# A pairwise-interaction tower: first tile turned two duos at a time, other squares computed transposed, later tiles in an evenly mixed order

## What was changed

The number of units of each kind, the work of each unit and the number of matmuls in it stay. Rows are waited for in gathers of two duos, and in tile 0 they are also turned two duos at a time, in eight turns. Two squares of four by four duos (four units each) change kind: (8..11) x (12..15) was across and is now upright, (0..3) x (8..11) was upright and is now across. Tiles 0 to 2 take the units in `READY_ORDER`, tiles 3 to 7 in `EVEN_ORDER`. The parts between the units get other places.

```diff
-UNITS = [upright((12, 13, 3), (14, 15, 1)),
-         across(12, 8), upright((8, 9, 3), (10, 11, 1)), across(13, 8), upright((13, 14, 2), (9, 10, 2)),
-         across(14, 8), across(15, 8),
-         upright((4, 8, 4)), across(12, 4), upright((5, 8, 4)), across(13, 4), upright((6, 8, 4)),
-         across(14, 4), upright((7, 8, 4)), across(15, 4), upright((4, 5, 3), (6, 7, 1)),
-         upright((0, 4, 4)), across(12, 0), upright((1, 4, 4)), upright((2, 4, 4)), across(13, 0),
-         upright((3, 4, 4)), upright((0, 8, 4)), across(14, 0), upright((1, 8, 4)), upright((2, 8, 4)),
-         across(15, 0), upright((3, 8, 4)), upright((0, 1, 3), (2, 3, 1)), upright((5, 6, 2), (1, 2, 2)), WITHIN]
+UNITS = [upright((12, 13, 3), (14, 15, 1)), upright((11, 12, 4)), upright((10, 12, 4)), upright((9, 12, 4)),
+         upright((13, 14, 2), (9, 10, 2)), upright((8, 12, 4)), upright((8, 9, 3), (10, 11, 1)),
+         upright((7, 8, 4)), upright((6, 8, 4)), upright((5, 8, 4)), across(12, 4), upright((4, 8, 4)), across(13, 4),
+         upright((4, 5, 3), (6, 7, 1)), across(14, 4), across(15, 4),
+         upright((3, 4, 4)), across(8, 0), upright((2, 4, 4)), across(9, 0), upright((1, 4, 4)), across(10, 0),
+         upright((0, 4, 4)), across(11, 0), upright((5, 6, 2), (1, 2, 2)), across(12, 0), across(13, 0),
+         upright((0, 1, 3), (2, 3, 1)), across(14, 0), across(15, 0), WITHIN]
+READY_ORDER = [0, 1, 2, 3, 4, 5, 6, 7, 8, 9, 10, 11, 12, 13, 14, 15,
+               16, 18, 17, 19, 20, 21, 23, 25, 22, 26, 28, 29, 24, 27, 30]
+EVEN_ORDER = [0, 10, 1, 12, 2, 3, 14, 4, 15, 5, 17, 6, 7, 19, 8, 21, 9, 11, 23, 13, 25, 16, 26, 18, 28, 20, 29, 22,
+              24, 27, 30]
+ORDERS = [READY_ORDER] * 3 + [EVEN_ORDER] * (TILES - 3)
...
+def turn_duos(t):
+    return GATHER_DUOS if t == 0 else 4
+
+def turn_waited_for(t, p):
+    return (DUOS - 1 - min(lowest_duo(u) for u in ORDERS[t][:p + 1])) // turn_duos(t)
...
-K_CHUNK_AFTER = {3: 0, 5: 1}
+K_CHUNK_AFTER = {2: 0, 3: 1, 5: 3}
...
     if t == 0:
-        for r, u in ((1, 1), (2, 7), (3, 16)):
-            parts[u].append(("x", 0, r))
+        for r in range(1, DUOS // turn_duos(t)):
+            parts[max(p for p in range(UPT) if turn_waited_for(t, p) < r or p == 0) + (r > 1)].append(("x", 0, r))
+    elif t < 3:
+        parts[5].append(("x", t, 2))
+        parts[14].append(("x", t, 3))
     else:
+        parts[6].append(("x", t, 3))
+    if t:
         parts[4].append(("h", t - 1))
-        parts[5].append(("x", t, 2))
-        parts[13].append(("x", t, 3))
-    for n, u in enumerate((9, 18, 30)):
-        parts[u] += [("fold", t, 2 * n), ("fold", t, 2 * n + 1)]
-    parts[30].append(("z", t))
-    if t < LAST:
-        parts[26].append(("x", t + 1, 0))
-        parts[30].append(("x", t + 1, 1))
+    for r, p in enumerate((26, 30) if t < 2 else (18, 24, 29) if t < LAST else ()):
+        parts[p].append(("x", t + 1, r))
+    for n, p in enumerate([p for p in range(UPT) if ORDERS[t][p] in ACROSS][3::4]):
+        parts[p + 3] += [("fold", t, 2 * n), ("fold", t, 2 * n + 1)]
+        if n == 2:
+            parts[p + 3].append(("z", t))
...
             def transpose_x(t, r):
-                gathers_in(pe, t, r)
-                for n in range(BATCH_DUOS):
-                    a = DUOS - BATCH_DUOS * (r + 1) + n
+                duos = turn_duos(t)
+                for batch in range(r * duos // GATHER_DUOS, (r + 1) * duos // GATHER_DUOS):
+                    gathers_in(pe, t, batch)
+                for n in range(duos):
+                    a = DUOS - duos * (r + 1) + n
```

More of the change, by code:

```diff
@@ L20 @@
 T_SLOTS = 6
-BATCH_DUOS = 4
-BATCHES = DUOS // BATCH_DUOS
-BATCH_GATHERS = 2 * BATCH_DUOS
+GATHER_DUOS = 2
+GATHERS = DUOS // GATHER_DUOS
 def pair_of(i, j):
@@ L63, with sums_in_order, lowest_duo, first_of_turn @@
 APT, SPT = len(ACROSS), len(SUMMED)
-FIRST_UNIT = [0, 1, 7, 16]
 GROUPS = APT // 2
+READY_ORDER = [0, 1, 2, 3, 4, 5, 6, 7, 8, 9, 10, 11, 12, 13, 14, 15,
[3 more added lines that the diff above has]
+ORDERS = [READY_ORDER] * 3 + [EVEN_ORDER] * (TILES - 3)
+for order in ORDERS:
+    assert sorted(order) == list(range(UPT)) and [u for u in order if u in ACROSS] == ACROSS
+def sums_in_order(t):
+    return [u for u in ORDERS[t] if u in SUMMED]
+def lowest_duo(u):
+    kind, what = UNITS[u]
+    return 0 if kind == "within" else what[1] if kind == "across" else min(run[0] for run in what)
+def turn_duos(t):
+    return GATHER_DUOS if t == 0 else 4
+def turn_waited_for(t, p):
+    return (DUOS - 1 - min(lowest_duo(u) for u in ORDERS[t][:p + 1])) // turn_duos(t)
+def first_of_turn(t, p):
+    return p == 0 or turn_waited_for(t, p) > turn_waited_for(t, p - 1)
 def places(u):
@@ L107, in hin_rows @@
     column = 0
-    for u in SUMMED:
+    for u in sums_in_order(LAST):
         for _, _, i, j, _ in places(u):
@@ L115, in hin_rows, with first_of_chunk @@
     return rows
+SUM_AT = {u: r * UNIT_PAIRS for r, u in enumerate(sums_in_order(LAST))}
 K_CHUNKS = [1, 2, 4, 4, 5, 8, 7]
-K_CHUNK_AFTER = {3: 0, 5: 1}
+K_CHUNK_AFTER = {2: 0, 3: 1, 5: 3}
 assert sum(K_CHUNKS) == UPT
 K_CHUNK_OF = [c for c, n in enumerate(K_CHUNKS) for _ in range(n)]
+def first_of_chunk(p):
+    chunks = [K_CHUNK_OF[u] for u in ORDERS[0][:p + 1]]
+    return p == 0 or max(chunks) > max(chunks[:-1])
 ACT_PAIRS_OF_TILE = 166
-ACT_PAIRS = [(r + 1) * ACT_PAIRS_OF_TILE // SPT - r * ACT_PAIRS_OF_TILE // SPT for r in range(SPT)]
+ACT_PAIRS = {u: (r + 1) * ACT_PAIRS_OF_TILE // SPT - r * ACT_PAIRS_OF_TILE // SPT for r, u in enumerate(SUMMED)}
@@ L125 @@
 EVACUATED_AHEAD = 2
 def parts_of(t):
-    parts = {u: [] for u in range(UPT + 1)}
+    parts = {p: [] for p in range(UPT)}
     if t == 0:
-        for r, u in ((1, 1), (2, 7), (3, 16)):
-            parts[u].append(("x", 0, r))
-    else:
+        for r in range(1, DUOS // turn_duos(t)):
[3 more added lines that the diff above has]
+        parts[14].append(("x", t, 3))
+    else:
+        parts[6].append(("x", t, 3))
@@ L146, in parts_of @@
     m = t // 2 - 1
     if t in (2, 4):
-        for n, u in enumerate((7, 15, 21, 24)):
-            parts[u].append(("l1", m, n))
+        for n, p in enumerate((8, 11, 15, 21) if t == 2 else (8, 13, 16, 26)):
+            parts[p].append(("l1", m, n))
     elif t in (3, 5):
-        for n, u in enumerate((7, 15)):
-            parts[u].append(("l2", m, n))
-        parts[21].append(("l3", m))
+        for n, p in enumerate((8, 14)):
+            parts[p].append(("l2", m, n))
+        parts[16].append(("l3", m))
@@ L154, in parts_of @@
     elif t == 6:
[L155 to L158, removed]
+        for n, p in enumerate((8, 10, 13, 16)):
+            parts[p].append(("l1", m, n))
+        for n, p in enumerate((22, 26)):
+            parts[p].append(("l2", m, n))
         parts[28].append(("l3", m))
     elif t == 7:
-        parts[7].append(("s1", 0))
-        parts[12].append(("s1", 1))
+        parts[8].append(("s1", 0))
@@ L163, in parts_of @@
+        parts[13].append(("s1", 1))
         parts[16].append(("s2", 0))
-        parts[21].append(("s3", 0))
+        parts[19].append(("s3", 0))
     return parts
@@ L169 @@
 TAIL = [("turn", 0), ("s2", 1), ("s3", 1)]
-BANK_USES = [("x", 0, 0)] + [part for t in range(TILES) for u in range(UPT) for part in PARTS[t][u]
+BANK_USES = [("x", 0, 0)] + [part for t in range(TILES) for p in range(UPT) for part in PARTS[t][p]
                              if part[0] not in ("fold", "z")] + TAIL
@@ L225, in tower_kernel @@
         ids_in = sem("ids_in")
-        gathered = [[sem(f"gathered{s}_{r}") for r in range(BATCHES)] for s in range(X_SLOTS)]
+        gathered = [[sem(f"gathered{s}_{r}") for r in range(GATHERS)] for s in range(X_SLOTS)]
         y_ready = sem("y_ready")
@@ L250, in gathers_in @@
         def gathers_in(eng, t, r):
-            eng.wait_ge(gathered[t % X_SLOTS][r], (t // X_SLOTS + 1) * 16 * BATCH_GATHERS)
+            eng.wait_ge(gathered[t % X_SLOTS][r], (t // X_SLOTS + 1) * 16 * 2 * GATHER_DUOS)
         def filled(part):
@@ L272, in _ @@
                 u += n
-            gathers_in(sp, 0, 2)
+            gathers_in(sp, 0, 5)
             sp.dma_start(w1[:, :, :], W1.rearrange("p (k n) -> p k n", k=BLOCKS)).then_inc(weights_in, 16)
@@ L308, in _ @@
                         bass.IndirectOffsetOnAxis(ap=ids_sb[:, t, f:f + 1], axis=0)).then_inc(
-                            gathered[t % X_SLOTS][n // BATCH_GATHERS], 16)
+                            gathered[t % X_SLOTS][n // (2 * GATHER_DUOS)], 16)
         @block.tensor
@@ L321, in transpose_x, with make_y @@
                 return last
[L323 to L328, removed]
+            def make_y(t, p):
+                unit, u = t * UPT + p, ORDERS[t][p]
+                if first_of_turn(t, p):
+                    xt_in(pe, t, turn_waited_for(t, p))
+                if t == 0 and first_of_chunk(p):
                     pe.wait_ge(k_in[K_CHUNK_OF[u]], 16)
@@ L361, in fold @@
             def fold(t, g):
```

(67 more changed lines are left out.)

## The computation

```python
e = stack([tbl_f[ids[:, f]] for f in range(32)], axis=1)        # 1024 x 32 x 64
z = sum(e, axis=-1)                                             # 1024 x 32
II, JJ = triu_indices(32, k=1)                                  # 496 pairs
outer = einsum('bpd,pde,bpe->bp', e[:, II], kernels, e[:, JJ])  # 1024 x 496
h = concatenate([z, outer, dense_ctx], axis=1)
h = maximum(h @ W_top1 + b_top1, 0)                             # 512
h = maximum(h @ W_top2 + b_top2, 0)                             # 256
y = h @ W_top3
```

## Baseline

| | |
|---|---|
| time, median of 3 runs | 463.25 us (463.16 to 463.81) |
| the profiled execution: its own time, its span | 463.78 us, 462.0 us |
| PE busy | 397.7 us, 86% |
| DVE busy | 372.4 us, 81% |
| ACT busy | 359.1 us, 78% |
| POOL busy | 242.4 us, 52% |
| chain that ended last | PE 54%, ACT 17%, DVE 12%, issue 9%, POOL 5%, DMA 2% |
| first and last copy of `acc` (one for each tile) begin at | 79.0 us, 440.9 us |

### Its profile

One profiled execution on the slowest core, in us unless ns is written; L12 is line 12 of the kernel. 1 busy time (PEld: TensorE's weight loads), 2 busy tenths in 40 slices (PEclk: granted clock), 3 DMA queues, 4 the chain that ended last, 5 costly groups with the idle time before them and its releaser, 6 DMA issues.

```text
span 462.0 us, 11759 instructions
## 1 busy us (share of the span) xinstructions
PE 397.7 (86%) x3920; PEld 269.1 (58%) x3920; DVE 372.4 (81%) x460; ACT 359.1 (78%) x2748; POOL 242.4 (52%) x262
## 2 busy tenths in 40 slices
PE   0276799898989999899989999999989999899882
PEld 0164445664467666665666666665666667676462
DVE  0145889999987988899888988899897877879940
ACT  1044879979995889879995889879995789958980
POOL 5777777777777777777777775777100000000000
PEclk9998999999989999999989999999999999999997
DMA  5687111111111111112411111113200000000000
GB/s 184 233 312 243 27 29 27 28 28 30 28 29 27 29 27 28 28 31 24 33 26 30 27 28 22 29 29 24 13 3 2 2 0 4 0 2 2 2 1 2
DMA packets 13261, 19.33 MB, mean 42 GB/s; under 512 B 7952, under 2 KB 7952, under 8 KB 12432
## 3 DMA queue, kind: packets, MB, share of 16 engines
q0 software_dynamic: 8192, 8.40, 11.3%
q1 hardware_dynamic: 5008, 10.17, 6.3%
HBM read 18.55 MB, written 0.00 MB: 40 GB/s over the span
## 4 chain that ended last, share of the span: by engine, by line
PE 54%; ACT 17%; DVE 12%; issue 9%; POOL 5%; DMA 2%; DVEq 0%
PE y L350 18%; ACT prod L573 15%; PE y L338 11%; PE acc L370 8%; PE bank L389 7%; DVE prod L546 5%; POOL x L306 5%; DVE prod_t L525 4%; PE bank L397 3%; PE bank L319 3%; DVE h_in L506 3%; PE acc L381 1%; DMA x<-in_tbl_dram,ids_sb 1%; ACT xt L589 1%; DMA ids_sb<-in_ids_dram 1%
## 5 line engine op out<-in xcount | busy, mean ns | idle before, releaser
L573 ACT ACTIVATE prod<-prod 128x64 f32<-128x64 f32 x1328 | 318.3, 243 | 43.3 <-DVE prod L546 40.9
L306 POOL DMA_INDIRECT x<-in_tbl_dram,ids_sb x256 | 241.7, 944 | 82.5 <-issue 77.1
L573 ACT ACTIVATION_READ_ACCUMULATOR prod<-prod 128x1 f32 x1328 | 251.2, 189 | 0.1
L546 DVE TENSOR_TENSOR prod<-y,x 128x1024 f32<-128x1024 f32 (+2 forms) x192 | 175.5, 951 | 47.6 <-PE y L350 35.9
L350 PE MATMUL y<-k_sb,xt 64*128 64x512 f32 (+4 forms) x1024 | 173.0, 461 | 12.3 <-DVE prod L546 5.0
L525 DVE TENSOR_TENSOR prod_t<-y,xt 128x1024 f32<-128x1024 f32 x96 | 116.8, 1217 | 13.6 <-PE y L338 13.4
L338 PEld LDWEIGHTS y<-xt,k_sb 64*128 64x128 f32 x1536 | 99.9, 194 | 43.9 <-issue 18.5
L350 PEld LDWEIGHTS y<-k_sb,xt 64*128 64x128 f32 x1024 | 80.1, 192 | 61.5 <-issue 27.2
L338 PE MATMUL y<-xt,k_sb 64*128 64x128 f32 x1536 | 107.6, 283 | 9.6 <-DVE prod L546 7.2
L506 DVE TENSOR_REDUCE h_in<-prod 128x7 f32<-128x448 f32 (+1 forms) x152 | 94.7, 628 | 0.0
L370 PE MATMUL acc<-prod_t,picks 128*32 128x256 f32 x768 | 47.4, 386 | 0.0
(11 more groups left out here) (33 smaller groups left out, 47.7 us busy)
## 6 DMA issues: line engine op xcount, KB each, us to landing
x<-in_tbl_dram,ids_sb POOLq DMA_INDIRECT x256, 2.5
k_sb<-in_L_rec_kernels_dram SPq DMA_DIRECT2D x2, 1024.0 KB, 5.7
k_sb<-in_L_rec_kernels_dram SPq DMA_DIRECT2D x1, 2048.0 KB, 7.8
k_sb<-in_L_rec_kernels_dram SPq DMA_DIRECT2D x1, 1792.0 KB, 12.4
k_sb<-in_L_rec_kernels_dram SPq DMA_DIRECT2D x1, 1280.0 KB, 8.1
w<-in_W_top_dram SPq DMA_DIRECT2D x1, 1280.0 KB
k_sb<-in_L_rec_kernels_dram SPq DMA_DIRECT2D x1, 512.0 KB, 4.2
w<-in_W_top_dram SPq DMA_DIRECT2D x1, 512.0 KB
```

The source lines that it names most:

```text
L306: nc.gpsimd.indirect_dma_start(x[:, t % X_SLOTS, f * DIM:(f + 1) * DIM], None, tables[f], bass.IndirectOffsetOnAxis(ap=ids_sb[:, t, f:f + ...
L546: done = nc.vector.tensor_tensor(made[:, :, cols], from_y[:, :, cols], both.to_broadcast([128, 2, count * DIM]), ALU.mult)
L573: done = nc.scalar.activation(cols, cols, ACT.Copy, accum_out=h_in[:, t % 2, at:at + 1])
```

## Measured

Run time went up by 3.6%.

The changed kernel takes 479.52 us (median of 5 runs) against 463.16 us before: a ratio of 1.036, 95% interval 1.033 to 1.040. It is 16.4 us slower. (463.16 us is the median of five runs of the kernel before; the prediction started from 463.25 us, the median of three.) The medians are over all runs, while the ratios leave out executions in a slower state, in which the granted clock was lower, as one of 488.98 us among these five. The profiled execution took 481.19 us, its span is 478.9 us.

What follows compares the result with a forecast made beforehand. Tile 0 was taken to wait for rows, later tiles to be bound by PE, not tightly. 463.25 - 3 (start) - 7 (tiles 3 to 7) + 2.5 (tiles 1 and 2) = 455.7 us; predicted 455.5, range 449.5 to 461.5 us.

Steps and rivals of the forecast that it cites:

- Start, forecast 3 us less: Tile 0: units moved into DVE's waits of 8.53 and 3.43 us for rows; only the second counted, 3 us less.
- Tiles 1 and 2, forecast 2.5 us more: Ten uprights after three: 27 us of ACT against some 20 of PE, mostly absorbed by slots; 2.5 us more.
- Tiles 3 to 7, forecast 7 us less: Even mixing of uprights takes back about half of PE's idle time, 1.5 us a tile, 7 us in all.
- The rival that was named: Thirteen uprights in a row delay bank copies behind ACT's sums, 5 us at each of two borders: 467 us; slower 0.14.
- the 3 us of the even order: In the rival's case, the even order in tiles 3 to 7 gains only 3 us.

## Afterwards

### Why the prediction was wrong

The prediction said 455.5 us, 7.7 us faster; the kernel is 16.4 us slower. The cause that outweighs the rest: in tiles 1 and 2 the order puts the summed units in a row, ten at the front behind three at the end of the tile before, and ACT cannot do their sums, nor the copies that PE waits for, in the time that PE takes for the same units. The two tiles took 56.1 and 61.0 us where they had taken 47.5 and 52.7, 16.9 us more. With all but one of ACT's sums left out in each of those ten units, and all else as in the changed kernel, they took 48.9 and 53.8 us and the kernel 462.95 us; with the even order in the two tiles, 46.1 and 51.6 us and the kernel 466.85 us.

- **Start, forecast 3 us less: the number came out, the gap that it was counted from did not close.** Tile 0 ends at 75.9 us, not 79.0 (76.2 to 78.4 us in the traces of five variants with the same units there). The prediction had two more units fill most of the 3.43 us that DVE waited before its eighth unit. DVE still waited 2.52 us there. The rows were there earlier, but PE stood 3.68 us for ACT's copy of them, which lay behind 8.3 us of ACT's sums: the same backlog that cost the time in tiles 1 and 2. The gain came in pieces: 1.5 us from the first long gap, 0.9 us here, the rest from smaller ones. That these add up to 3 us is luck.
- **Tiles 1 and 2, forecast 2.5 us more: the step that failed.** The prediction set 27 us of ACT against some 20 us of PE in the run and said that "the slots absorb most of it". The mechanism was seen, its size was not: that ACT bounds a run of uprights gave the forecast its gain in tiles 3 to 7, and was set aside for the longer run here. ACT was busy without a break for 30.5 and 31.2 us, and PE idled 8.1 and 6.9 us in that time. Slots hold products that DVE has made; they do nothing for the copies out of the one PSUM bank, which ACT does in a fixed order between its sums. PE, in its own fixed order, waited 2.70 us for the copy of `h` and 2.95 us for that of the last rows in tile 1, 2.6 and 3.0 us in tile 2. Seven slots in place of five gained nothing (482.51 us). With the last rows' copy placed earlier, its wait vanished in tile 1; in tile 2, where a matmul of layer 1 now stood right behind it, it grew to 4.0 us; the kernel stayed at 480.33 us.
- **The clock was no term of the sum.** Behind the waits TensorE was granted less: 0.88 on average in tile 1, where it had been 1.00. The same matmuls kept PE busy for 4.6 us more in tile 1 and 2.3 us more in tile 2, which is two fifths of the 16.9 us by the busy times; how much of it a full clock would have given back was not shown, as PE waited for ACT in the first part of the tile in any case. In the kernel without the run's sums the clock in tile 1 was 1.00.
- **The rest of the tile could not make up for it.** The uprights that moved to the front left a second part rich in across units, in which PE was busy 24.6 of 25.6 us and 29.2 of 29.8 us while ACT was half idle.
- **Tiles 3 to 7, forecast 7 us less: not seen.** What follows tile 2 took 285.9 us against 282.8. In the traces of three variants that keep this order there (the last rows turned earlier in tiles 1 and 2, seven slots, ACT's sums left out) it took 283.6 to 289.3 us. So the 3 us more are no larger than the differences between traces, and the 7 us less are in none of them. (Five tiles at 1.5 us are 7.5 us, which the sum counted as 7; nothing hangs on it.) The forecast took half of PE's idle time as the gain; that idle time was in fact no smaller (30.3 us, against 26.2 us before). With the former succession of kinds in these tiles, on the new units, the kernel took 489.11 us, so on these units, and with the parts in their new places, the even order is worth having. Why these tiles are still no shorter than before stays open; the new units and the new places of the parts were not separated.
- **The rival that was named was the right one.** It had the copies held up behind ACT's sums at two borders, at 5 us each, and 467 us. The two tiles behind these borders cost 8.5 us more each, and the 3 us of the even order that were to stand against them did not come. Being slower was given 0.14.

### What to carry to other kernels

When units of different cost to an engine are put in another order, sum that engine's time over the longest run, not over the tile: here a stretch that begins with 13 summed units took ACT 30 us, its copies included, in which PE had 22 us of work, though over a tile both have room. Buffers soften such a run only for what passes through them; a copy that another engine waits for and that stands in the same in-order queue is late by the whole backlog. In an engine that is near its limit, each such wait is paid at once, and perhaps once more by the clock, which here was 0.77 behind a wait of 2.95 us.

### What the runs showed of the hardware

- A halt for which the profile names no engine of the core. In tile 5, 42 to 45 us behind the copy of `acc` that closes tile 4, DVE stood for 4.87 us in the changed kernel, 4.21 us with the even order from tile 1 on, 3.06 us without the run's sums, and 2.90 to 6.23 us over the traces of the changed kernel and its six variants; the kernel before has none of this kind. At that time, in the changed kernel, ACT's sums, else 0.24 us apart, were up to 0.96 us apart, and PE had gaps of its own. DVE's row in the timeline of the changed kernel (start us, us, what it ran, idle before it):

```profile
337.00 1.22 DVE L574 TENSOR_TENSOR prod_t<-y,xt 128x1024 f32<-128x1024 f32 x1 [4.87 <-remote]
```

And that of the kernel with the even order from tile 1 on:

```profile
319.64 1.22 DVE L571 TENSOR_TENSOR prod_t<-y,xt 128x1024 f32<-128x1024 f32 x1 [4.21 <-remote]
```

It returns near the same place of the program in kernels whose medians lie between 462.95 and 489.11 us. The cause is open. The Trainium skill ("Runtime: NRT & Kernel Launch", Instruction fetch mechanics) says that instructions are fetched in blocks, at a cost that is mostly hidden; no run here shows whether a fetch is behind this halt.
